# Attention run as 16 head groups in a row, with its row maxima split on GpSimd

### What is the reference?

```python
def layer(x):
    x = x + attention(layernorm(x))
    x = x + mixture(layernorm(x))
    x = x + state_space(layernorm(x))
    return x + mixture(layernorm(x))

def attention(x):                       # 4 batches, 1024 rows, 16 heads of 16
    q, k, v = split(x @ Wqkv.T)
    attn = softmax(einsum('gqd,gkd->gqk', q, k) / 4.0, axis=-1)
    ctx = einsum('gqk,gkd->gqd', attn, v)
    return ctx @ Wproj.T + bproj
```

### What does the change do?

The loops over batches become one loop over 16 groups: the last weighing of a batch goes into the first step of the next one, as between other groups, and so does the last context transpose. VectorE still reduces the maxima to 16 per partition; the split into three bf16 parts moves from VectorE, after the transpose, to GpSimd, ahead of it, and one bf16 matmul with an identity turns all three parts. ScalarE copies them out of the bank, and one transfer instead of three loads them. The maxima are positive now and the constant rows are -1. GpSimd normalizes the rows of the next batch instead of VectorE. At the start, GpSimd's three fills of the constant rows are replaced by one fill of 128x1024 and three transfers, and the first projection of queries and keys comes after the third instead of the second pair of transposes.

```diff
+def shared_bank_uses(q):
+
+    b, j = divmod(q, NQ)
+    uses = [(9, "ctx", 0), (MAX_STEP + 1, "max", 2 * q + 1)]
+    if q > 0:
         uses.append((1, "ctx", 1))
-    if not (last and j >= 2):
+    if q + 2 < QUADS:
         uses += [(2, "qk", 0), (4, "qk", 1)]
-    if j == NQ - 1 and not last:
+    if j == NQ - 1 and b < NB - 1:
         uses += [(at, "v", g) for g, at in enumerate((6, 7, 8, 10))]
-    if j == 1 and not last:
+    if j == 1 and b < NB - 1:
         uses += [(LN_STEP + 2 * k, "ln", k) for k in range(PAIRS)]
-    uses.append((9, "ctx", 0))
-    uses.append((MAX_STEP + 1, "max", 0))
-    if not (last and j == NQ - 1):
-        uses.append((TB + MAX_STEP + 1, "max", 1))
-    if j == NQ - 1:
+    if q + 1 < QUADS:
+        uses.append((TB + MAX_STEP + 1, "max", 2 * q + 2))
+    else:
         uses.append((KS_STEPS, "ctx", 1))
     return sorted(uses, key=lambda use: use[0])
...
-                for r, part_ready in enumerate((nm_hi, nm_mid, nm_split)):
-                    sp.wait_ge(part_ready, g + 1)
-                    sp.dma_start(QS[ROWS + r:ROWS + r + 1, q % STACKS, half, :, :].rearrange("r m t -> r (m t)"),
-                                 NMS[:, r, :]).then_inc(nm_loaded[q % NQ], 16)
+                sp.wait_ge(misc_free, MAX_USE[g] + 1)
+                sp.dma_start(QS[ROWS:SROWS, q % STACKS, half, :, :].rearrange("r m t -> r (m t)"), NMS[:, :]).then_inc(nm_loaded[q % NQ], 16)
...
+            pool.memset(KS[:, 0, 0, :], -1.0).then_inc(const_ready, 1)
...
-            def ones_rows(slot):
-
-                if slot > 0:
-                    pool.wait_ge(ks_ones, slot)
-                pool.memset(KS[ROWS:P, slot, :, :], 1.0).then_inc(ks_ones, 1)
-
-            pool.wait_ge(ln0_rs, PAIRS)
-            for slot in range(STACKS):
-                ones_rows(slot)
-            pool.wait_ge(ks_ones, STACKS)
+            def split_maxima(g):
+
+                pool.wait_ge(nm_red, g + 1)
+                if g > 0:
+                    pool.wait_ge(nmT_ready, g)
+                pool.tensor_tensor(NMP[:, 0, :], NM[:, :], zeros[:, 0:PAIRED], ALU.add).then_inc(nm_step, 1)
+                pool.wait_ge(nm_step, 4 * g + 1)
+                pool.tensor_tensor(NR[:, :], NM[:, :], NMP[:, 0, :], ALU.subtract).then_inc(nm_step, 1)
+                pool.wait_ge(nm_step, 4 * g + 2)
+                pool.tensor_tensor(NMP[:, 1, :], NR[:, :], zeros[:, 0:PAIRED], ALU.add).then_inc(nm_step, 1)
+                pool.wait_ge(nm_step, 4 * g + 3)
+                pool.tensor_tensor(NMP[:, 2, :], NR[:, :], NMP[:, 1, :], ALU.subtract).then_inc(nm_step, 1)
...
+            def normalize_ahead(b, k):
+
+                for u in range(2):
+                    t = 2 * k + u
+                    pool.wait_ge(ln0_rs, b * PAIRS + (k + 1))
+                    pool.wait_ge(tr0_ready, b * TB + (t + 1))
+                    pool.tensor_scalar(XN0[:, u, :], XIN[:, t, :], MV[:, t, 0:1], RS[:, t:t + 1],
+                                       ALU.subtract, ALU.mult).then_inc(xn0_ready, 1)
+
+            split_maxima(0)
+            for q in range(QUADS):
+                b, j = divmod(q, NQ)
+                if j < NQ - 1:
+                    pool.wait_ge(pv_done, q * KS_STEPS + 2)
+                    values(j + 1, (j + 1) % 2)
+                for ks in range(KS_STEPS + 1):
+                    if j == 0 and b < NB - 1 and ks in range(LN_STATS_STEP + 1, LN_STATS_STEP + 1 + 2 * PAIRS, 2):
+                        first_norm_scale(b + 1, (ks - LN_STATS_STEP) // 2)
+                    if j == 1 and b < NB - 1 and ks in range(LN_STEP - 1, LN_STEP - 1 + 2 * PAIRS, 2):
+                        normalize_ahead(b + 1, (ks - LN_STEP + 1) // 2)
+                    for use, job, arg in uses_at(q, ks):
+                        if job == "qk":
+                            split(q + 2, arg, use)
+                        if job == "max":
+                            split_maxima(arg)
+                        if job == "v" and arg == 3:
+                            pool.wait_ge(misc_free, use + 1)
+                            pool.wait_ge(pv_done, q * KS_STEPS + 2)
+                            values(0, 0)
...
+            act.wait_ge(const_ready, CONSTS)
+            minus_ones = KS[ROWS:SROWS, 0, 0, :].unsqueeze(1)
+            act.dma_start(KS[ROWS:SROWS, 0, 1:QH, :], minus_ones.to_broadcast([SROWS - ROWS, QH - 1, S])).then_inc(ks_ones, 16)
+            for slot in range(1, STACKS):
+                act.dma_start(KS[ROWS:SROWS, slot, :, :], minus_ones.to_broadcast([SROWS - ROWS, QH, S])).then_inc(ks_ones, 16)
...
-                if k == PAIRS // 2 - 1:
+                if k == PAIRS - 2:
...
+            def maxima_out(g):
+                act.wait_ge(nmT_ready, g + 1)
+                act.activation(NMS[:, :], ps[0:3 * PAIRED, 7, 0:P], ACT.Copy).then_inc(misc_free, 1)
...
-                pe.wait_ge(nm_red, g + 1)
+                pe.wait_ge(nm_step, 4 * (g + 1))
                 shared_bank(use)
-                pe.transpose(ps[0:PAIRED, 7, 0:P], NM[:, :], ident[:, :]).then_inc(nmT_ready, 1)
+                pe.matmul(ps[0:3 * PAIRED, 7, 0:P], NMP[:, :, :].rearrange("p r a -> p (r a)"), ident_bf[:, :],
+                          start=True, stop=True).then_inc(nmT_ready, 1)
...
-                if k == PAIRS // 2:
+                if k == PAIRS - 1:
...
+            def weigh_before(step, m):
+
+                if step > 0:
+                    q, ks = divmod(step - 1, KS_STEPS)
+                    weigh_values(q, q % NQ, ks, m)
...
+            for q in range(QUADS):
+                b, j = divmod(q, NQ)
+                for ks in range(KS_STEPS):
+                    if ks % TB == 0:
+                        pe.wait_ge(nm_loaded[j], 16 * (2 * b + ks // TB + 1))
+                    step = q * KS_STEPS + ks
+                    units = max_units_of(q, ks)
+                    if units and ks == MAX_STEP + 1:
+                        b1, j1 = divmod(q + 1, NQ)
+                        pe.wait_ge(stack_ready[j1], 16 * STACK_DMAS * (b1 + 1))
+                        pe.wait_ge(late_queries[j1], 16 * PARTS * (b1 + 1))
+
+                    for job, arg in STEP_ORDER:
+                        if job == "row":
+                            for g, n in units[arg:arg + 1]:
+                                row_scores(g, n)
+                        if job == "score":
+                            scores(j, step, ks, arg)
+                        if job == "weigh":
+                            weigh_before(step, arg)
+                    side_jobs(q, ks)
+            for m in range(QH):
+                weigh_before(QUADS * KS_STEPS, m)
+            side_jobs(QUADS - 1, KS_STEPS)
...
-            def minus_maxima(g):
-                dve.wait_ge(max_taken, maxima_taken(g, MAX_UNITS - 1))
-                dve.tensor_reduce(NM[:, :], MX[:, :].rearrange("p (a k) -> p a k", k=2), AX.X, ALU.max,
-                                  negate=True).then_inc(nm_red, 1)
-                dve.wait_ge(nm_red, g + 1)
-
-            def split_maxima(g, use):
-                dve.wait_ge(nmT_ready, g + 1)
-                dve.tensor_copy(NMS[:, 0, :], ps[0:PAIRED, 7, 0:P]).then_inc(nm_hi, 1)
-                dve.wait_ge(nm_hi, g + 1)
-                dve.tensor_tensor(NR[:, :], ps[0:PAIRED, 7, 0:P], NMS[:, 0, :], ALU.subtract).then_inc(misc_free, 1)
-                dve.wait_ge(misc_free, use + 1)
-                dve.tensor_copy(NMS[:, 1, :], NR[:, :]).then_inc(nm_mid, 1)
-                dve.wait_ge(nm_mid, g + 1)
-                dve.tensor_tensor(NMS[:, 2, :], NR[:, :], NMS[:, 1, :], ALU.subtract).then_inc(nm_split, 1)
-
-            def normalize_context(b, j, half):
-
-                q = b * NQ + j
+                if n == 0 and g > 1:
+                    dve.wait_ge(nm_red, g - 1)
+                dve.tensor_reduce(MX[:, g % 2, n:n + 1], ps[:, ROW_BANK + unit % ROW_BANKS, :], AX.X, ALU.max).then_inc(max_taken, 1)
+
+            def pair_maxima(g):
+                dve.wait_ge(max_taken, (g + 1) * MAX_UNITS)
+                if g > 0:
+                    dve.wait_ge(nm_step, 4 * g)
+                dve.tensor_reduce(NM[:, :], MX[:, g % 2, :].rearrange("p (a k) -> p a k", k=2), AX.X, ALU.max).then_inc(nm_red, 1)
```

More of the change, by code:

```diff
@@ L43 @@
 STACKS = 3
+QUADS = NB * NQ
 SCORE_BANKS = 3
@@ L141, in max_units_of, with uses_at @@
         ahead, first = g + 2, STEP_UNITS * (s - MAX_STEP - 1)
[L142 to L154, removed]
+    return [(ahead, n) for n in range(first, first + STEP_UNITS)] if ahead < 2 * QUADS else []
+def shared_bank_uses(q):
+    b, j = divmod(q, NQ)
+    uses = [(9, "ctx", 0), (MAX_STEP + 1, "max", 2 * q + 1)]
+    if q > 0:
         uses.append((1, "ctx", 1))
-    if not (last and j >= 2):
+    if q + 2 < QUADS:
         uses += [(2, "qk", 0), (4, "qk", 1)]
-    if j == NQ - 1 and not last:
+    if j == NQ - 1 and b < NB - 1:
         uses += [(at, "v", g) for g, at in enumerate((6, 7, 8, 10))]
-    if j == 1 and not last:
+    if j == 1 and b < NB - 1:
```

(241 more changed lines are left out.)

### Where does the old version spend its time?

One profiled execution on the slowest core, in us unless ns is written; L12 is line 12 of the kernel. 1 busy time (PEld: TensorE's weight loads), 2 busy tenths in 40 slices (PEclk: granted clock), 3 DMA queues, 4 the chain that ended last, 5 costly groups with the idle time before them and its releaser, 6 DMA issues.

```text
span 1815.2 us, 27571 instructions
## 1 busy us (share of the span) xinstructions
PE 1715.2 (94%) x8974; PEld 873.8 (48%) x8975; DVE 1287.9 (71%) x2537; ACT 940.6 (52%) x1848; POOL 504.9 (28%) x597
## 2 busy tenths in 40 slices
PE   5999999999999999999998999988999999989998
PEld 3233342333323333232274699544646474656995
DVE  5899878888888887889366433576686766764334
ACT  1277666677666775767732333245363736323331
POOL 4120111100121110110312566211616160734661
PEclk8699999999999999999999999998999999999999
DMA  3322211122222012220212323410000000043226
GB/s 86 59 36 36 36 36 44 18 34 36 52 43 36 17 21 36 36 36 1 94 64 108 107 93 92 138 41 23 1 30 1 29 0 23 0 167 101 92 90 200
DMA packets 70553, 99.62 MB, mean 55 GB/s; under 512 B 12977, under 2 KB 54066, under 8 KB 70194
## 3 DMA queue, kind: packets, MB, share of 16 engines
q1 hardware_dynamic: 61042, 76.05, 17.2%
q0 software_dynamic: 7680, 20.98, 3.7%
q10 hardware_dynamic: 1728, 1.27, 0.2%
HBM read 44.39 MB, written 23.07 MB: 37 GB/s over the span
## 4 chain that ended last, share of the span: by engine, by line
PE 73%; DVE 9%; POOL 7%; issue 6%; ACT 3%; DMA 1%; DVEq 0%; POOLq 0%; SPq 0%; ACTq 0%
PE ps L1125 13%; PE ps L1151 13%; PE ps L1139 11%; PE ps L1386 4%; PE ps L1105 3%; PE ps L1478 3%; PE ps L1468 3%; PE ps L1338 3%; DVE MX L1648 3%; PE ps L1292 2%; PE ps L1297 2%; PE ps L1396 2%; POOL experts_y L716 2%; POOL XR L711 2%; PE ps L1114 2%
## 5 line engine op out<-in xcount | busy, mean ns | idle before, releaser
L859 ACT ACTIVATE PB<-ps 128x512 f32<-128x512 f32 x1024 | 547.1, 599 | 248.5 <-PE ps L1139 246.6
L1648 DVE TENSOR_REDUCE MX<-ps 128x1 f32<-128x512 f32 x1024 | 639.0, 680 | 35.2 <-PE ps L1125 29.8
L1125 PE MATMUL ps<-KS,QS 96*128 96x512 bf16 x1024 | 400.4, 392 | 10.3 <-DVE MX L1648 9.7
L1139 PE MATMUL ps<-QS,KS 99*128 99x512 bf16 x1024 | 347.4, 381 | 2.5 <-ACT PB L859 2.3
L1151 PE MATMUL ps<-PB,VQ 128*32 128x512 f32 x2048 | 275.7, 605 | 0.1
L1125 PEld LDWEIGHTS ps<-KS,QS 96*128 96x128 bf16 x1024 | 99.4, 97 | 337.8 <-DVE MX L1648 279.9
L1386 PE MATMUL ps<-XRT,WT 128*128 128x128 f32 x1280 | 156.1, 275 | 3.0 <-DVE WT L1911 3.0
L1139 PEld LDWEIGHTS ps<-QS,KS 99*128 99x128 bf16 x1024 | 99.7, 98 | 118.2 <-ACT PB L859 52.4
L1386 PEld LDWEIGHTS ps<-XRT,WT 128*128 128x128 f32 x1280 | 149.4, 192 | 3.5 <-issue 1.9
L629 POOL TENSOR_TENSOR HML<-R,zeros 128x512 bf16<-128x512 f32 x30 | 38.3, 1275 | 321.3 <-DVE R L1628 321.3
L637 POOL TENSOR_TENSOR VQ<-VS,zeros 128x512 f32<-128x512 f32 x16 | 20.3, 1269 | 319.4 <-PE ps L1151 240.1
(11 more groups left out here) (249 smaller groups left out, 2453.4 us busy)
## 6 DMA issues: line engine op xcount, KB each, us to landing
QS<-HML SPq DMA_DIRECT2D x192, 64.0 KB, 3.4
KS<-HML SPq DMA_DIRECT2D x96, 128.0 KB, 4.4
ARENA<-in_w_gu SPq DMA_DIRECT2D x16, 512.0 KB, 6.9
experts_x<-XS SPq DMA_DIRECT2D x16, 512.0 KB, 2.9
XS<-experts_y SPq DMA_DIRECT2D x16, 512.0 KB, 5.1
XIN<-in_x SPq DMA_DIRECT2D x16, 256.0 KB, 4.4
X<-in_x SPq DMA_DIRECT2D x4, 1024.0 KB, 9.9
WD<-in_w_down SPq DMA_DIRECT2D x2, 2048.0 KB, 9.3
```

The costliest lines, as they stand in the source:

```text
L859: act.activation(PB[:, ks % 2, m, :], ps[:, (step * QH + m) % SCORE_BANKS, :], ACT.Exp, scale=float(HD) ** -0.5).then_inc(exp_done, 1)
L1125: pe.matmul(ps[:, ROW_BANK + unit % ROW_BANKS, :], QS[0:ROWS, q % STACKS, half, m, qt * P:(qt + 1) * P], KS[0:ROWS, q % STACKS, m, kh * HA ...
L1139: pe.matmul(ps[:, n % SCORE_BANKS, :], KS[0:SROWS, slot, m, kt * P:(kt + 1) * P], QS[0:SROWS, slot, half, m, :], start=True, stop=True).th ...
L1648: dve.tensor_reduce(MX[:, n:n + 1], ps[:, ROW_BANK + unit % ROW_BANKS, :], AX.X, ALU.max).then_inc(max_taken, 1)
```

### What were the times without the change?

| | |
|---|---|
| median of 3 runs | 1813.46 us (1812.56 to 1817.37) |
| profiled execution: time, span | 1816.96 us, 1815.2 us |
| span 70 to 260 us: busy PE, DVE, ACT, POOL | 188.05, 165.24, 130.28, 26.12 us of 190 |
| granted clock, 0 to 70 us; 70 to 260 us | 0.74; 0.99 |
| first query/key projection of a group starts, in the chain | 398.81, 449.63, 509.19 us |
| four value projections between 449.63 and 509.19 us | 1.73 us each |
| a step without side job, from weighing to weighing | 2.84 us (388.31 to 391.15 us) |
| transpose of the maxima, in the chain | 0.11 us |

### Did it help?

New time over old: 1.030, so slower.

The changed kernel takes 1871.44 us (median of 5 runs, 1860.85 to 1875.02) against 1814.36 us before (median of 5 runs): 1.030 times as long, 95% interval 1.028 to 1.032. That is 57 us slower.

What follows compares the result with a forecast made beforehand. The prediction took TensorE to bound attention: 39 us of added waits less 23 us of gains made 16 us slower, trimmed to 13. It forecast 1826 us, range 1806 to 1842.

Steps and rivals of the forecast that it cites:

- TensorE sets the pace in attention: In attention, TensorE's matmuls run almost without a gap, 2.84 us per four-head step; a wait before them costs its full length.
- the maxima are split 5.0 us behind the projection: After a group's second query/key projection, GpSimd splits the maxima about 5.0 us later; TensorE waits 2.2 us, 14 groups, 31 us.
- GpSimd's other work lengthens six of the waits: In three groups GpSimd first normalizes two tiles, in three it awaits VectorE's moments: some 1.4 us more each, 8 us.
- the sum may be trimmed by 3 us: The net 16 us slower was trimmed to 13 because TensorE may arrive late at the maxima's transpose.
- the start wins 8 us: At the start, normalizations without GpSimd's fills fall from 7.08 to about 0.6 us; with the maxima's split, about 8 us gained.
- three batch ends win 1.8 us each: A group across a batch end lasts 1.8 us longer than the next plus its value projections; three ends gain 5 us.
- work taken off VectorE wins 8 us: In attention, TensorE's waits for VectorE, at most 0.8 us a group, shrink: 14 groups, 8 us gained.
- smaller transposes win 2 us: The smaller transposes were to give a gain of 2 us.
- All gains together: Gains at the start, batch ends, TensorE's waits for VectorE and smaller transposes: about 23 us in sum.

### Why the forecast had the direction and not the size

The main cause: the split of the row maxima stands on GpSimd behind the split of the projection's remainder (what the first bf16 part of a projection leaves over). GpSimd works in order, and TensorE, which sets the pace, waits for it in 14 of 16 groups. This costs twice: the waits themselves, about 45 us, and TensorE's clock, which falls at most of them, about 28 us. The rest of the change gains about 16 us. 45 + 28 - 16 = 57 us, from 1814.4 to 1871.4 us. Three kernels show it: with the split moved one step ahead in GpSimd's order, all work kept, the time was 1798.4 us; with the wait left and filled with matmuls that nothing reads it was 1843.0 us. The first is the kernel without waits; the second has the waits without the fall of the clock. Hence 1843.0 - 1798.4 = 45 us for the waits and 1871.4 - 1843.0 = 28 us for the clock. These are differences of medians, and they add up to the 57 us because of that.

The traces give the same three terms for attention alone. Its last weighing starts at 905.9 us in the kernel before, at 884.5 us with the split earlier, at 926.3 us with the wait filled and at 951.4 us in the changed kernel: gains of 21 us, waits of 42 us, and 25 us for the clock. The profiled execution of the changed kernel is the fastest of its five, and what follows attention took 908 to 915 us in these four executions, so each term is good to a few us.

Step by step:

- That TensorE sets the pace in attention, so that a wait put in front of it costs its full length: right, and too little. The cost of a wait was taken as its length. In the trace of the changed kernel, TensorE's granted clock is 0.96 over 838 us of attention (before: 1.00 over 791 us), and behind twelve of the 14 waits it is at 0.53 to 0.76 over 7 us, a mix of its two levels, 1.2 and 2.4 GHz. The weighings of one step take 1.87 us there instead of 0.99 us. This missing term of 28 us is the step that failed. The Trainium skill, TensorE: Matmul & The Clock Gate, section "HAM oscillation — how this bites in real kernels", tells of a matmul kernel in which the wait for a transfer between bursts of matmuls sends the array back to the low clock, so that each burst starts cold. The trace agrees in twelve cases of 14; in the other two the clock stayed at 1.00.
- That the maxima are split 5.0 us behind the projection of queries and keys, and TensorE reaches their transpose 2.84 us behind it: right. The split ended 5.02 us behind the projection, and the wait was 2.2 us in eight groups, as forecast.
- That GpSimd's other work lengthens six of the waits by some 1.4 us each, 8 us in all: near. Where GpSimd first waits for VectorE's moments (means and variances of the next batch's rows), the wait was 3.40 us, 1.2 more. Where it first normalizes two tiles, 4.66 us, 2.4 more, as a tile takes 1.22 us on GpSimd and not the 0.7 us that 1.4 us for two comes to. That makes 11 us instead of 8. The 14 waits sum to 8 x 2.23 + 3 x 3.40 + 3 x 4.66 = 42 us, forecast 39.
- That the sum may be trimmed by 3 us, as TensorE may come late to the transpose: wrong; it came on time, 2.83 us behind the projection.
- That the start wins 8 us: it won 7.5 us. The two normalizations that had taken 7.08 us beside GpSimd's three fills took 0.62 us with the new start; no run takes the fills away alone.
- That three batch ends win 1.8 us each: near. Over a batch end, three steps from weighing to weighing took 11.05 us in the kernel before and 8.97 us with the split earlier, 2.1 us less.
- That work taken off VectorE wins 8 us: the size was near, the reason isn't borne out. TensorE's waits for VectorE's maxima are gone from the steps of the changed kernel; in the kernel before, they were these (50 to 830 us, one of 0.6 us ahead of the first step; us, times, longest), and one of them stands in the chain of waits like this:

```profile
PE ps L1125 <- DVE MX L1648: 6.8, 15, 0.9
```

```profile
244.71 0.69 DVE R L1628
245.40 2.39 DVE MX L1648 x4
247.79 0.20 DVE NMS L1658
...
248.01 0.29 DVE NR L1660
...
248.32 0.22 DVE NMS L1662
...
248.57 0.28 DVE NMS L1664
248.85 0.61 DVE MX L1648
...
249.51 0.39 PE ps L1125
```

VectorE's split of the maxima (NMS, NR) stood behind the remainder (R) and ahead of a reduction that TensorE waited for. With the four operations back on VectorE, but right behind the reduction of the maxima and so ahead of the remainder, the kernel took 1796.1 us, its groups lasted as long as with the split on GpSimd, and these waits were gone as well. So what the traces point at is the place of the split and not VectorE's load; no run isolates it.

- That smaller transposes win 2 us: wrong in sign. The step that holds the new transpose takes 3.11 us in the chain, with the old one 2.95 us. At two such steps in each of 14 groups that is an estimated loss of 4.5 us.

All gains together were forecast at 23 us; measured, the kernel without waits is 0.990 times the one before (0.987 to 0.992), 19 us less in that comparison.

The forecast of 13 us over the kernel before was 44 us short of the measured 57 us: 28 us for the clock, 6 us for waits (45 us against 39), 7 us for gains (16 us against 23) and the 3 us trimmed. The direction came from the waits, which were forecast for the right reason; most of the missing size is the clock.

### What carries over to other kernels?

When work moves to an engine with little load, look at what stands ahead of it in that engine's order and at when its consumer arrives; a low busy share says nothing on either. When the consumer is TensorE, ask what its clock does behind the wait: here that added 28 us to waits of 45 us. The cure was to issue the small job as soon as its input is there, ahead of a long one that would still wait for its own.

### What did the runs show of the hardware?

The clock fell behind waits of only 2.2 us, but not behind each of that length: in the profiled execution of the changed kernel six of the eight were followed by it. Nine, 14 or 20 matmuls that nothing reads, in place of most of the idle time (0.3 to 0.4 us of it were left), held the clock at 1.00 (62 to 900 us).

The same normalization of a 128x256 float32 tile took 0.41 us on VectorE and 1.22 us on GpSimd (lines of the changed kernel, ns min/median/max, first and last start):

```profile
L664 POOL TENSOR_SCALAR XN<-XIN,MV,RS x24: 1215/1223/1233, 140.8 to 624.5; 128x256 f32<-128x256 f32 x24
...
L1624 DVE TENSOR_SCALAR XN<-XIN,MV,RS x8: 380/406/412, 8.3 to 13.3; 128x256 f32<-128x256 f32 x8
```

The Trainium skill, GPSIMD Engine Reference, section "4.1 Engine selection", calls one-input elementwise work on GpSimd roughly line-rate, and two-input work about half as fast as on VectorE. Here the operation with one tensor as input (and two numbers per partition) took three times as long, and the measurement decides. The subtraction in the split of the remainder, 128x512 with two tensors as inputs, took 1.16 us on GpSimd and 0.69 us on VectorE at the start of the changed kernel, 1.7 times as long.
